# Turned u rows, divisions on ScalarE, a seam in halves, and an earlier mean in a two-layer graph attention kernel

## The edit

- u of layer 0: TensorE transposes 32 columns of u at a time in two steps, VectorE copies the result as 16 rows of 256 values, and two DMAs store the rows. Before, eight DMAs stored u straight from the partitions. The loads of u and h0 are issued at other places.
- In groups 0 to 6 of layer 0 the division by the softmax denominator is eight ScalarE activations, one per tile.
- The chain between the layers: the next h, its split, its transposes and its columns in halves or thirds; the exponentials of the weights and of the rows are two steps, and the row factors are made later.
- The mean: its first masks are made ahead of and between the last sums of layer 1, and one residual sum is made earlier, in a third buffer; the order of four chunks is changed.
- The end: TensorE runs the last chunk tile by tile, VectorE finishes in pieces of three tiles, and the last output goes in two DMAs.

```diff
 def row_exp(E):
     act.wait_ge(mn_r, E + 1)
     if E < NG - 1:
+        for it in range(IT):
+            last = nc.scalar.activation(att[:, it, :], av[:, it, 0:C], ACT.Copy, scale=rd[:, it:it + 1])
+        last.then_inc(at_r, 1)
+        act.wait_ge(at_r, E + 1)
...
+def turn_u(h, pb):
+    pe.wait_ge(u_r, 12 * h + 12)
+    for side in range(2):
+        last = nc.tensor.transpose(pb[0:16, 0:256].rearrange("s (p b) -> s b p", b=2)[:, side, :],
+                                   vu[:, 1, 32 * h:32 * h + 32].rearrange("p (s b) -> p b s", b=2)[:, side, :], identf[:, :])
+    last.then_inc(ur_p, 1)
...
+def u_rows(h, pb):
+    dve.wait_ge(ur_p, h + 1)
+    nc.vector.tensor_copy(urow[h], pb[0:16, 0:256]).then_inc(ur_r, 1)
...
 for k in range(NG):
-    store_u(k)
+    if k == 4:
+        store_rows(0)
     pool.wait_ge(mm_out, 3 * k + 3)
     pool.dma_start(dgrp(m0_d, k), m0[k]).then_inc(m0_st[k], 16)
-    if 1 <= k < 3:
-        load_u(k - 1)
-load_h0(0)
-load_h0(1)
+    if k == 5:
+        load_u(0)
+        load_u(1)
+store_rows(1)
...
 elu(e)
-residual(e)
+residual_half(e, 0)
+residual_half(e, 1)
+low_half(NG + e, 0)
 on_mask(1, 0, 2)
-low(NG + e)
+low_half(NG + e, 1)
...
-columns_out(NG + e)
+for r in range(3):
+    columns_last(NG + e, r)
...
 scales(1)
-scales_end(1)
+weight_scales(1)
 split_first(1)
...
 take_ht3(5)
+pick_half(0)
 sums_out(NG + 7)
-split_y(4)
+pick_half(1)
 row_scales(NG + 7)
-pick_half(0)
-lonely_add(NG + 7)
 y_and_base(5, 0, tpb)
-pick_half(1)
+lonely_add(NG + 7)
+split_y(4)
...
+for it in range(IT):
+    for q in range(QC):
+        V = 2 * LU + u + q
+        for b in range(2):
+            last = nc.tensor.matmul(acc_m[1][it], columns(onb[V % NS], it, b), wf16[:, c * TC + 2 * q + b, :],
+                                    start=False, stop=(q == QC - 1 and b == 1), skip_group_check=True)
+    if it in (2, 5, 7):
+        last.then_inc(summed, 1)
```

More of the change, by code:

```diff
@@ L123, in gnn_program @@
         ymul = sb("ymul", [P, T], FP32)
[L124 removed]
+        hsum = sb("hsum", [P, 2 * NG + 1], FP32)
         hs = sb("hs", [P, 1], FP32)
[L126 removed]
+        pmx = sb("pmx", [P, 2, NG + 2], FP32)
         hmx = sb("hmx", [P, 2, 2], FP32)
@@ L183, in gnn_program @@
         xg = [stg[i][:, :, 2:] for i in range(2)]
+        urow = [stg[h][0:16, :, :].rearrange("s t c -> s (t c)")[:, 0:256] for h in range(2)]
         woff = wsplit[:, :, :].bitcast(FP16)
@@ L213, in wide16 @@
             return v.unsqueeze(2).to_broadcast([P, 16, C])
-        MORDER = [(0, c) for c in range(6)] + [(1, c) for c in range(6)] + [(0, 6), (0, 7), (1, 6), (1, 7)] + \
+        MORDER = [(0, c) for c in range(6)] + [(1, c) for c in range(6)] + [(0, 6), (1, 6), (0, 7), (1, 7)] + \
                  [(g, c) for g in range(2, NG) for c in range(NCH)]
@@ L230, in gnn_program @@
         u_st = [sem(f"u_stored{i}") for i in range(2)]
+        ur_p, ur_r, u0_st = sem("u_rows_turned"), sem("u_rows_taken"), [sem(f"u_rows_stored{h}") for h in range(2)]
         ub_in = [sem(f"u_loaded{i}") for i in range(2)]
@@ L251, in gnn_program @@
         lch, base_r = sem("norm_chain"), sem("base_ready")
-        base_st = [sem(f"base_stored{i}") for i in range(2)]
+        base_st = [sem(f"base_stored{i}") for i in range(3)]
         mixed, eq, used, summed, taken, mch = sem("mixed"), sem("equal_one"), sem("eq_used"), sem("mean_sums_done"), sem("mean_sums_taken"), sem("mean_chain")
@@ L257, in gnn_program, with h_done @@
         NWA, NWT = 16 * 6, 16 * 8
+        def h_done(E):
+            return E + 1 if E < NG - 1 else E + 2
         def nth(l, c):
@@ L319, in store_u, with store_rows @@
                 def store_u(X):
-                    l, k = X // NG, X % NG
-                    pool.wait_ge(u_r, 3 * X + 3 if l == 0 else 2 * NG + X + 1)
-                    pool.dma_start(u_v[l, k], vu[:, 1, grp(k)].rearrange("p (q b) -> p q b", b=2)).then_inc(u_st[X % 2], 16)
+                    k = X % NG
+                    pool.wait_ge(u_r, 2 * NG + X + 1)
+                    pool.dma_start(u_v[1, k], vu[:, 1, grp(k)].rearrange("p (q b) -> p q b", b=2)).then_inc(u_st[X % 2], 16)
+                def store_rows(h):
+                    pool.wait_ge(ur_r, h + 1)
+                    pool.dma_start(u0_v[0, h], urow[h]).then_inc(u0_st[h], 16)
                 def load_u(G):
-                    pool.wait_ge(u_st[G % 2], 16 * 4 if 2 <= G < NG else 16 * (G // 2 + 1))
+                    if G < NG:
+                        pool.wait_ge(u0_st[G // 4], 16)
+                    else:
+                        pool.wait_ge(u_st[G % 2], 16 * ((G - NG) // 2 + 1))
                     if G >= 2:
@@ L350, in _ @@
                         load_u(e + 2)
+                    if e == 0:
+                        load_h0(0)
+                        load_h0(1)
                     X = NG + e
@@ L388, in _ @@
                 store_base(NG - 1)
-                for i in range(2):
-                    pool.wait_ge(base_st[i], 16 * NG // 2)
+                for i in range(3):
+                    pool.wait_ge(base_st[i], 16 * len(range(i, NG, 3)))
                 for g in range(NG):
@@ L412, in high, with high_half, take_half @@
                     nc.scalar.activation(hcat[X % 2][:, :, 0:C], hb[X % 2][:, :, :], ACT.Copy, scale=hq[:, 0, 0:1]).then_inc(hi_r, 1)
+                def high_half(X, h):
+                    half = slice(4 * h, 4 * h + 4)
+                    act.wait_ge(h_r, X - NG + 1 + h)
+                    if h == 0:
+                        act.wait_ge(tT, X - 1)
+                    nc.scalar.activation(hcat[X % 2][:, half, 0:C], hb[X % 2][:, half, :], ACT.Copy, scale=hq[:, 0, 0:1]).then_inc(hi_r, 1)
+                def take_half(X, h, tb):
+                    act.wait_ge(tT, X + 1 + h)
+                    if h == 0:
+                        act.wait_ge(mm_done, 3 * (X - 1))
+                    nc.scalar.activation(hT[X % 2][:, 512 * h:512 * h + 512], tb[:, :].bitcast(FP16)[:, 512 * h:512 * h + 512], ACT.Copy,
+                                         accum_out=hsum[:, X + h:X + h + 1]).then_inc(hT_r, 1)
                 def take_ht(X, tb):
@@ L431, in products @@
                         act.wait_ge(m_st[X % 2], 16 * ((X - NG) // 2))
+                    if X < NG + 2 and r == 0:
+                        act.wait_ge(u0_st[X % 2], 16)
                     if r == 0:
@@ L436, in products, with weight_exps, row_exps @@
                     nc.scalar.activation(stg[X % 2][:, 3 * r:3 * r + nt, :], pv[:, :, C:HC], ACT.Copy, scale=hq[:, 0, 1:2]).then_inc(mm_out, 1)
-                def exps(l):
-                    act.wait_ge(ea, l + 1)
-                    nc.scalar.activation(expv[:, :, :], expv[:, :, :], ACT.Exp)
+                def weight_exps(l):
+                    act.wait_ge(ea, 2 * l + 1)
+                    nc.scalar.activation(expv[:, :, :], expv[:, :, :], ACT.Exp).then_inc(eb, 1)
+                def row_exps(l):
+                    act.wait_ge(ea, 2 * l + 2)
                     nc.scalar.activation(rowf[:, :, :], rowf[:, :, :], ACT.Exp).then_inc(eb, 1)
@@ L526, in _ @@
                 store_codes(0)
-                exps(0)
+                weight_exps(0)
                 for n in range(NT):
@@ L544, in _ @@
                     ramps(0, n, 3)
+                    if n == 1:
+                        row_exps(0)
                     if g > 0 and r == 7:
@@ L561, in _ @@
                 products(X, 2, tpb)
+                ramps(1, 0, 3)
                 row_exp(NG - 1)
-                high(X + 1)
-                ramps(1, 0, 3)
-                take_ht(X + 1, tpb)
+                high_half(X + 1, 0)
+                high_half(X + 1, 1)
+                take_half(X + 1, 0, tpb)
+                take_half(X + 1, 1, bank[4])
                 for r in range(3):
                     products(X + 1, r, bank[r])
-                exps(1)
+                weight_exps(1)
                 for n in range(1, NT):
@@ L576, in _ @@
                             cast_middle(1, r)
+                    if n == 3:
+                        row_exps(1)
                     if g > 0 and r == 4:
@@ L579, in _ @@
                 row_exp(2 * NG - 1)
-                for g in range(NG):
+                for g in range(NG - 1):
                     act.wait_ge(o_r, g + 1)
                     act.dma_start(out_v[g], pairs(fin[g % 2])).then_inc(o_st[g % 2], 16)
-                for i in range(2):
-                    act.wait_ge(o_st[i], 16 * NG // 2)
+                act.wait_ge(o_r, NG + 1)
+                act.dma_start(out_v[NG - 1][:, 0:3, :], pairs(fin[1])[:, 0:3, :]).then_inc(o_st[1], 16)
+                act.wait_ge(o_r, NG + 2)
+                act.dma_start(out_v[NG - 1][:, 3:4, :], pairs(fin[1])[:, 3:4, :]).then_inc(o_st[1], 16)
+                act.wait_ge(o_st[0], 16 * NG // 2)
+                act.wait_ge(o_st[1], 16 * (NG // 2 + 1))
             @block.vector
@@ L637, in low, with low_half @@
```

(109 more changed lines are left out.)

77 lines of the change are left out of this document (32 added, 45 removed).

## What the kernel has to compute

```python
x: (8192, 64) float32;  adj: (8192, 8192) int32, about 0.2% ones
def _gat_layer(h, adj_mask, W_l, lw, lb, a):
    Wh = h @ W_l
    L1, L2 = (lw[:C], lw[C:])
    u = Wh @ L1 @ a
    v = Wh @ L2 @ a
    c = lb @ a
    e = jax.nn.leaky_relu(u + v.T + c, negative_slope=ALPHA)
    scores = jnp.where(adj_mask, e, NEG_INF)
    att = jax.nn.softmax(scores, axis=1)
    return jax.nn.elu(att @ Wh)
...
h = jnp.maximum(_layernorm(x), 0.0); h0 = h
for i in range(2):
    h = ALPHA * h0 + (1.0 - ALPHA) * _gat_layer(h, adj > 0, ...)
    outs.append(h)
x = x + concatenate(outs) @ mlp_w + mlp_b
h = jnp.maximum(_layernorm(x), 0.0)
a = (adj == 1); x1 = a @ h / sum(a, axis=1)
out = x + concatenate([x1, h]) @ weight + bias
```

## The kernel as it stood

| | before |
|---|---|
| median of 3 runs | 1748.6 us (1746.08 to 1748.69) |
| profiled execution: its own time, its span | 1748.78 us, 1746.7 us |
| TensorE (PE) busy | 1533.3 us, 88% |
| VectorE (DVE) busy | 1533.1 us, 88% |
| ScalarE (ACT) busy | 1274.0 us, 73% |
| mean granted TensorE clock | 0.974 |
| packets, and those under 512 B | 114,876, 9,184 |

### One profiled run, no edit

How to read it: one execution, slowest core, us unless ns; L and a number is a source line. 1 busy time by engine, 2 the same in 40 slices (tenths; PEclk the granted TensorE clock), 3 DMA queues, 4 the chain that set the end, 5 groups by cost and what they waited for, 6 DMA issues and landing times. The chain is left out here.

```text
span 1746.7 us, 50205 instructions
## 1 busy us (share of the span) xinstructions
PE 1533.3 (88%) x21779; PEld 1486.9 (85%) x21779; DVE 1533.1 (88%) x2473; ACT 1274.0 (73%) x1411; POOL 91.5 (5%) x124
## 2 busy tenths in 40 slices
PE   2367888888898888888789999999999999799998
PEld 2267878787888888787789999999999999799998
DVE  8889999999999999999788777869688788986665
ACT  4767898889898889898689999999999994000000
POOL 1300000101000010101010000000000000000000
PEclk9689999999999999999889999999999999999999
DMA  8988999999999999997211212122121110133231
GB/s 277 274 347 325 373 366 391 360 409 373 407 382 391 382 380 410 358 409 286 61 44 44 62 38 67 33 68 62 38 62 50 55 52 26 62 117 87 88 94 41
DMA packets 114876, 356.01 MB, mean 204 GB/s; under 512 B 9184, under 2 KB 17376, under 8 KB 114656
## 3 DMA queue, kind: packets, MB, share of 16 engines
q1 hardware_dynamic: 91040, 304.27, 46.6%
q0 software_dynamic: 9152, 29.43, 6.0%
q10 hardware_dynamic: 14464, 19.11, 3.3%
HBM read 325.45 MB, written 27.33 MB: 202 GB/s over the span
## 5 line engine op out<-in xcount | busy, mean ns | idle before, releaser
L461 ACT ACTIVATE region<-ub,bigv 128x1024 uint8<-128x1024 f32 x1024 | 1095.8, 1151 | 28.6 <-PE bank L1512 11.2
L1506 PE MATMUL bank<-wsplit,region 128*128 128x195 bf16 x8192 | 784.2, 249 | 42.2 <-DVE region L831 33.6
L1506 PEld LDWEIGHTS bank<-wsplit,region 128*128 128x128 fp8e3 x8192 | 691.7, 98 | 54.4 <-DVE region L831 37.8
L1512 PE MATMUL bank<-wsplit,region 128*128 128x130 f16 x8192 | 557.5, 221 | 64.3 <-DVE region L841 63.1
L1512 PEld LDWEIGHTS bank<-wsplit,region 128*128 128x128 fp8e3 x8192 | 499.8, 98 | 91.4 <-DVE region L841 87.6
L841 DVE SCALAR_TENSOR_TENSOR region<-region 128x512 uint32<-128x512 uint32 x512 | 338.7, 681 | 9.4 <-PE bank L1512 8.6
L831 DVE SCALAR_TENSOR_TENSOR region<-region 128x512 uint32<-128x512 uint32 x512 | 334.4, 681 | 10.8 <-ACT region L461 10.7
L853 DVE TENSOR_SCALAR region<-region 128x4096 uint8<-128x4096 int32 x128 | 292.1, 2282 | 10.0 <-DMA region<-in_adj 9.9
L1719 PE MATMUL bank<-wsplit,region 128*128 128x129 f16 x4096 | 242.6, 221 | 11.2 <-DVE region L1338 11.2
L1719 PEld LDWEIGHTS bank<-wsplit,region 128*128 128x128 fp8e3 x4096 | 240.3, 98 | 12.6 <-DVE region L1338 12.6
L1338 DVE TENSOR_SCALAR region<-region 128x512 uint32<-128x512 uint32 x256 | 100.3, 423 | 43.1 <-PE bank L1719 38.0
(11 more groups left out here) (193 smaller groups left out, 678.1 us busy)
## 6 DMA issues: line engine op xcount, KB each, us to landing
region<-in_adj SPq DMA_DIRECT2D x128, 2048.0 KB, 11.1
region<-codes_d SPq DMA_DIRECT2D x128, 256.0 KB, 2.6
codes_d<-region ACTq DMA_DIRECT2D x64, 256.0 KB, 6.4
ub<-u_d POOLq DMA_DIRECT2D x16, 512.0 KB, 8.2
hg<-h_d POOLq DMA_DIRECT2D x16, 256.0 KB, 5.9
stg<-m_d POOLq DMA_DIRECT2D x16, 256.0 KB, 5.1
region<-in_x SPq DMA_DIRECT2D x4, 512.0 KB, 6.9
h_d<-wsplit POOLq DMA_DIRECT2D x4, 512.0 KB, 4.6
```

What stands on the lines that cost most here:

```text
L461: last = nc.scalar.activation(sv[:, b, :], ub[G % 2][:, :], ACT.Relu, bias=bigv[l][:, t:t + 1], scale=BIG)
L1506: return nc.tensor.matmul(acc_on[it], columns(onb[U % NS], it, b), wsplit[:, c * TC + 2 * q + b, 0:WC], start=(c == 0 and q == 0 and b == ...
L1512: return nc.tensor.matmul(acc_off[it], columns(offb[U % NO], it, b), woff[:, c * TC + 2 * q + b, WO:WO + WF], start=(c == 0 and q == 0 and ...
```

## Forecast, written ahead of the run

VectorE was taken to set the pace through layer 0, busy 579.68 of 580 us; savings of 4.3 + 5.5 + 3.5 + 3 + 2 = 18.3 us gave 1730.3, stated as 1730 us, range 1721 to 1740.

## On the chip

Faster: a run takes 0.74% less time than it did.

The changed kernel took 1735.1 us (median of 4 runs, 1733.98 to 1736.79) against 1748.2 us before (4 runs); the ratio is 0.9926, 95% interval 0.9915 to 0.9938. That is 13.1 us less, where 18.3 were forecast. The profiled execution took 1734.81 us, with a span of 1733.0 us.

What follows compares the result with a forecast made beforehand.

Steps and rivals of the forecast that it cites:

- four-byte elements: Start of the kernel: u stored in single elements of four bytes, taken as the cause of VectorE's 9.9 us adjacency wait.
- The start: VectorE's adjacency wait: 7 us back, less about 1.5 us for two turned copies and the TensorE trip; 5.5 us.
- The division: Layer 0, seven masked groups: dividing the attention sums on ScalarE instead of VectorE, 676 ns each, saves about 4.3 us.
- a ScalarE with room: Layer 0: ScalarE, busy 511.96 of 580 us, can take eight small operations per group.
- The chain between the layers: TensorE's gap from 858.5 to 881.9 us: halves overlap transposes, products and maxima, row factors leave the chain; 3.5 us.
- The mean: TensorE's 4.25 us wait for the first mask starts earlier; 2 us of moved residual sum plus overlap, 3 us.
- 1 us of overlap: At the mean: 1 us counted beside the 2 us of the moved residual sum, though VectorE stays full afterwards.
- The end: Closing operations, such as the 0.75 us addition over eight tiles, work on the last two tiles only; 2 us.
- The way to a slower kernel: Layer 0: late stored rows and ramps make VectorE wait some 3 us per group, 21 us, 1751 us; slower 0.03.

## Review

### Why the prediction was right in direction and too high in size

**The main cause.** The forecast was 18.3 us less, the result 13.1 us, inside the range; in the spans of the two profiled executions it is 13.7 us, which the parts below add up to. The largest part of the gain is that VectorE, which sets the pace through layer 0, no longer waits at the start for the adjacency matrix. Before, u (one value of the scores per row) was stored from the partitions in scattered pairs of values while the matrix streamed in; a load of 2 MB of the matrix issued from 66 to 74 us then took 28.7 us to land, and VectorE waited 9.9 us in three places. With six of those eight stores left out of the old kernel, and nothing else of the change, the waits were gone and the time fell from 1747.05 to 1739.1 us. The prediction gave the stores four-byte elements; the pattern makes pairs, 8 bytes, 512 to a store. The cause was right. The loads of h0, moved by the same change, made no difference once the stores were gone: put back early they left the time at 1733.8 us. The 7.9 us are the stores' price in the old order of loads; put back beside the rows in the changed kernel, where u and h0 are loaded later, they slowed the DMA less (287 GB/s from 66 to 76 us, 202 before) and cost 1.5 us between the medians. No run separates the size of the pieces from their number or from the number of stores. The adjacency issues of 66 to 74 us in the two traces (size, median us to landing), first before:

```profile
region<-in_adj SPq DMA_DIRECT2D x1, 2048.0 KB, 28.7
```

and after:

```profile
region<-in_adj SPq DMA_DIRECT2D x1, 2048.0 KB, 9.9
```

The Trainium skill, page "DMA: Bandwidth & Descriptors", section "Specifications", says that transfers want at least 512 bytes for full rate and that smaller ones are read, modified and written back; by that the rows of 1 KB should be nearly free and the pairs dear, and the 202 GB/s of before against 382 after, both from 66 to 76 us, agree. No run here shows the reading back itself.

**The start: forecast 5.5 us, measured 6.5.** The forecast was 7 us of the wait back and 1.5 us paid for turning u. All 9.9 us came back, and 2.9 us were paid for the first turn (TensorE's transpose of u and VectorE's copy of it); another 0.5 us was lost before the first conversion, where both kernels do the same. So the sum came close because two errors and this scatter nearly cancelled. The price was mis-sized because it was counted as two copies and a trip. What cost was TensorE's place in the order: it stopped 3.7 us for VectorE's columns ahead of products that VectorE itself needed, and VectorE then waited 1.27 and 1.15 us for them. With the first turn one step later the kernel took 1731.0 us, and VectorE was 3.35 us further on at the end of the conversions, 2.4 us of it by the turn.

**The division: forecast 4.3 us, measured 2.6.** The mechanism was right: each of seven groups got one operation shorter, and a place in VectorE's queue is 0.60 us, 4.2 us in all. (Seven times the 676 ns that the forecast names would be 4.7 us, not its 4.3; the distance of starts is what counts.) VectorE's lead over the kernel before grew by 0.57 to 0.61 us from one row group to the next, but for the two steps in which it waited for the matrix. With the division back on VectorE the kernel took 1737.4 us and was 3.0 us behind at the last conversion. Missing is what came into the stretch: VectorE waited 0.9 us for the matrix in two places where it had waited 0.1 us, and with the division back it waited in neither; a VectorE closer to the DMA's rate (385 GB/s at a full busy share) would explain it; 0.3 us went for the row factors that the shortened chain had put off; and 0.4 us was a stall at 167.6 us that the trace puts down to no engine and that is there with the division back too. The forecast of a ScalarE with room held: it went from 511.96 to 525.89 busy us in 580, and VectorE never waited for a ramp there.

**The chain between the layers: forecast 3.5 us, measured 3.25.** TensorE's gap went from 23.45 to 20.20 us. VectorE's timelines split it. Before:

```profile
874.19 0.22 DVE L721 TENSOR_REDUCE hmx<-vu 128x1 f32<-128x64 f32 x1
...
879.73 0.29 DVE L776 TENSOR_TENSOR av<-hw,expv 128x130 f32<-128x130 f32 x1
```

and after:

```profile
863.46 0.22 DVE L801 TENSOR_REDUCE hmx<-vu 128x1 f32<-128x64 f32 x1
...
867.62 0.29 DVE L864 TENSOR_TENSOR av<-hw,expv 128x130 f32<-128x130 f32 x1
```

From the end of layer 0's matmuls to the maxima it was 15.7 us and is 14.0 (halves and thirds, 1.7 us); from the maxima to the first split 5.5 and now 4.2 us (row work put off, 1.4 us). Layer 1 gave 0.6 us back, all of it in its first row group: VectorE's lead is 11.63 us at that group's denominators and 11.65 us at those of the seventh. The row work put off now runs there, which would explain it. The whole of this paragraph rests on the two traces; no run puts a piece of the chain back.

**The mean: forecast 3 us, measured 0.4.** This step failed. The reasoning saw that VectorE stays full and yet counted 1 us of overlap beside 2 us of the residual sum that moved out of the stretch. From the last h3 product ahead of the mean (h3 is the h of the second layer norm) to the wait that had been TensorE's last, 1.4 us were gained. The residual sum was not taken out but moved just ahead: VectorE's lead was 11.63 us before it, 9.51 us behind it and 10.53 us at its last copy before the mean, so only about half of those 2.1 us fell into time in which VectorE had waited anyway. This is read from the traces (VectorE's timelines, first before):

```profile
1460.22 0.30 DVE L1213 CAST wsplit<-fac 128x64 f16<-128x64 f32 x1
...
1476.30 0.69 DVE L1192 COPY hT<-bank 128x512 uint32<-128x512 uint32 x1 [0.60 <-PE bank L1458]
```

and after:

```profile
1450.71 0.31 DVE L1316 CAST wsplit<-fac 128x64 f16<-128x64 f32 x1
...
1465.77 0.68 DVE L1295 COPY hT<-bank 128x512 uint32<-128x512 uint32 x1
```

No run moves the sum alone. With the old order of VectorE's work put back, and the residual sum left where the change had put it, that stretch was as long as with the new one (58.16 and 58.15 us) and the kernel took 1733.9 us: the first masks ahead of the last sums gained nothing. Then 0.9 us were lost again, 0.6 of them in a wait that the kernel before does not have (TensorE's timeline of the changed kernel):

```profile
1554.01 6.15 PE L1865 MATMUL bank<-wsplit,region 128*128 128x129 f16 x103 [0.59 <-DVE region L1447]
```

It is there in the run with the old order too, so that order isn't its cause; the new order of four chunks and the later first output were not tried alone.

**The end: forecast 2 us, measured 1.6.** From the last matmul to the end it was 5.4 us and is 3.8. From the last matmul to VectorE's last operation it fell from 2.6 to 1.7 us: the closing operations on two tiles instead of eight, 0.35 us against 0.75 for the addition, are as forecast. The other 0.7 us the forecast didn't name: the last output is stored in two DMAs, and the 64 KB that go last landed in 1.6 us where the 256 KB had taken 2.3 us. The stores of the last output (KB, us to landing), first before:

```profile
out<-hb ACTq DMA_DIRECT2D x1, 256.0 KB, 2.3
```

and after:

```profile
out<-hb ACTq DMA_DIRECT2D x1, 192.0 KB, 2.1
out<-hb ACTq DMA_DIRECT2D x1, 64.0 KB, 1.6
```

This rests on the two traces alone.

**The way to a slower kernel** that was named, late rows and late ramps, did not come true in the changed kernel, but a small form of it exists: with the element stores issued beside the rows, ScalarE waited 8.5 us for u and VectorE 3.8 us for a cast, and the kernel took 1736.6 us.

### What to carry to other kernels

- A small store can cost more than its bytes: 4 KB scattered in pairs, next to a stream that the pacing engine lives on, is worth turning into rows on TensorE. Place the turn behind the products that others wait for; that alone was 2.4 us of VectorE's time here, and 4.1 us between the medians.
- When one engine is full, count places in its queue by the distance of starts, and follow fixed points of the work through both traces: here reordering within the full engine moved waits and gained nothing, and taking work out gained until the next supplier was reached.

### What the runs showed of the hardware

- Records of VectorE can lengthen with no time behind them: masks of 128x512 were recorded at 696 ns in the changed kernel, at 681 with the divisions back on VectorE and at 679 in the run with the later turn, which has them on ScalarE, but at 708 in the old kernel without six of the element stores, which has them on VectorE, always with 0.60 us from start to start. So the divisions aren't the cause; what is stays open.
- A full DMA busy share does not give the rate: at 1.03 it was 202 GB/s before and 415 GB/s in the old kernel without six of the element stores. The whole kernel's count of packets under 512 bytes hardly showed these stores either: 9,184 before and 8,976 after, 208 fewer for 4,096 pairs; from 40 to 100 us it is 592 against 365.
